# Mamba-2 block with a binary-difference FFN on 8 cores: the last quad of pairs in halves, and the first LayerNorm's rstd applied to the gate and up products

### What is the reference?

```python
# L0_attn: Mamba-2 (128 heads of 64, state 128, 8 groups), x is (2, 512, 512)
proj = x @ in_proj_w.T                      # gate | hBC | dt
hBC = silu(causal_conv1d(hBC, conv_w, conv_b))
Y = (Y_diag + Y_off).reshape(b, s, H, P) + hs * D        # chunked scan, chunks of 128
g = Y.reshape(b, s, INTER) * silu(gate)
gg = g.reshape(b, s, G, INTER // G)         # 8 groups of 1024
gg = gg * rsqrt(mean(gg * gg, -1) + EPS)
attn = (gg.reshape(b, s, INTER) * norm_w) @ out_proj_w.T
x = layernorm(x + attn)                     # the first LayerNorm: x1
# L0_ffn: W = base + mean(|w - base|) * sign(w - base) for W1, W2, W3 (1792 x 512)
h = silu(x @ W1.T) * (x @ W3.T)
x = layernorm(x + h @ W2.T)
```

### What does the change do?

The last quad (pairs 60 to 63) becomes two parts of two pairs. Pairs 60 and 61 stay in `ps_off` and `ps_diag`; the sums of pairs 62 and 63 go to halves of `ps_proj[1]` and `ps_gate`. VectorE reads and gates the first part within step 65 (where two units of `form` stood; those of step 66 go as well) and the second behind the loop. TensorE transposes the first part between `project_out(56)` and `project_out(57)`, the second behind `project_out(61)`. Squares and scaled evictions on ScalarE are by part too, and `mean_square` of the last group adds a third term. Three units of `form` now stand between this `mean_square` and the last `out_add`. In the first LayerNorm VectorE subtracts the mean alone from `x1`; GpSimd's rstd goes to a column of its own and is used as `scale` of the gate's Silu and as the scalar of the `up` product and of the last residual.

```diff
@@ -20,6 +20,7 @@
 PPG = PAIRS // G
 QP = 4
 QUADS = PAIRS // QP
+PARTS = QUADS + 1
 HPQ = 2 * QP
 HPG = 2 * PPG
 TAPS = 4
@@ -116,7 +117,7 @@
     par = sb("par", [P, PAIRS, PV])
     bcp = sb("bcp", [P, G, 2, TAPS + 1])
     dtp, tiny, neg_half, ln = sb("dtp", [P, 2]), sb("tiny", [P, 8]), sb("neg_half", [P, 1]), sb("ln", [P, 10])
-    ssq, ssv, rs = sb("ssq", [P, QUADS]), sb("ssv", [P, G]), sb("rs", [P, G])
+    ssq, ssv, rs = sb("ssq", [P, PARTS]), sb("ssv", [P, G]), sb("rs", [P, G])
     f_raw2 = sb("f_raw", [P, 2 * 2 * FN])
     f_raw = [f_raw2[:, i * 2 * FN:(i + 1) * 2 * FN].rearrange("p (t n) -> p t n", t=2) for i in range(2)]
     dist, dist3, coeff = sb("dist", [P, 3 * FU]), sb("dist3", [P, 3]), sb("coeff", [P, 3])
@@ -141,7 +142,8 @@
     w_late = x_tok2[:, 0:(W13 - MIDDLE) * FN].rearrange("p (u n) -> p u n", n=FN)
     w_down = attn[:, 0:FU * FN]
     w_down_u = w_down.rearrange("p (u n) -> p u n", n=FN)
-    x1, x1T = outacc, conv[0][:, :].rearrange("p (k n) -> p k n", k=KD)
+
+    x1, rstd, x1T = outacc, ln[:, 9:10], conv[0][:, :].rearrange("p (k n) -> p k n", k=KD)
     h = w_raw3[:, 0:FF]
     f_gate = [w_raw3[:, FF + i * FN:FF + (i + 1) * FN] for i in range(2)]
     hT = f_raw2[:, 0:FT * P].rearrange("p (t n) -> p t n", n=P)
@@ -220,10 +222,26 @@
     def out_at(i):
         if i < PAIRS:
             return pairs_at(i, OUT_LAG)
-        return {PAIRS: [PAIRS - OUT_LAG, PAIRS - OUT_LAG + 1], STEPS - 1: [PAIRS - PPG, PAIRS - PPG + 1]}.get(i, [])
+        return {PAIRS: [PAIRS - OUT_LAG, PAIRS - OUT_LAG + 1], STEPS - 1: [PAIRS - PPG + 1]}.get(i, [])
 
     def ps_proj_of(m):
         return (ps_proj[0], ps_proj[1], ps_off)[m % 3] if m < G else ps_proj[m % 2]
+
+
+    def part_of(j):
+        return min(j // QP, QUADS - 1) + (j >= PAIRS - QP // 2)
+
+    def part_pairs(c):
+        first = PAIRS - QP // 2 if c == PARTS - 1 else c * QP
+        return range(first, PAIRS - QP // 2 if c == PARTS - 2 else min(first + QP, PAIRS))
+
+    def part_cols(c):
+        return slice(part_pairs(c)[0] % QP * P, (part_pairs(c)[-1] % QP + 1) * P)
+
+    def part_banks(c):
+        if c < PARTS - 1:
+            return ps_off[:, part_cols(c)], ps_diag[:, part_cols(c)]
+        return ps_proj[1][:, 0:HID // 2], ps_gate[:, 0:HID // 2]
 
     def ps_out_of(j):
         return ps_out if j < PAIRS - PPG else bank[0]
@@ -247,6 +265,7 @@
     SQ_STEP = Y_STEP + 1
     EVICT_STEP = GT_STEP + 1
     MS_STEP = QP + SQ_STEP + 1
+    HALF_STEP = PAIRS - QP // 2 + TOK_LAG
     RS_STEP = MS_STEP + 1
     ADD_STEP = PPG - 1 + OUT_LAG + 1
 
@@ -376,17 +395,20 @@
                 act.wait_ge(g_done, q - 1)
             nc.scalar.activation(sg[q % 2][:, :], ps_gate[:, :], ACT.Silu).then_inc(sg_done, 1)
 
-        def square(q):
-            act.wait_ge(g_done, q + 1)
-            nc.scalar.activation(junk[:, :], g[q % 2][:, :], ACT.Square, accum_out=ssq[:, q:q + 1]).then_inc(sq_done, 1)
-
-        def gT_out(q):
-            act.wait_ge(pe_gT, q + 1)
+        def square(c):
+            q, cols = part_pairs(c)[0] // QP, part_cols(c)
+            act.wait_ge(g_done, c + 1)
+            nc.scalar.activation(junk[:, cols], g[q % 2][:, cols], ACT.Square, accum_out=ssq[:, c:c + 1]).then_inc(sq_done, 1)
+
+        def gT_out(c):
+            q = part_pairs(c)[0] // QP
+            act.wait_ge(pe_gT, c + 1)
             if q >= 2:
                 act.wait_ge(pe_out, QP * (q - 1))
-            for i in range(QP):
+            for j in part_pairs(c):
+                i = j % QP
                 last = nc.scalar.activation(gT[q % 2][:, i * P:(i + 1) * P], ps_misc[:, i * P:(i + 1) * P], ACT.Copy,
-                                            scale=norm_w(q * QP + i))
+                                            scale=norm_w(j))
             last.then_inc(gT_done, 1)
 
         def distance(f):
@@ -466,12 +488,15 @@
             if f_unit(i - 2) is not None:
                 distance(f_unit(i - 2))
 
-        gT_out(QUADS - 1)
-        square(QUADS - 1)
+        for c in range(QUADS - 1, PARTS):
+            gT_out(c)
+            square(c)
 
         def f_silu(c):
             act.wait_ge(pe_g, c + 1)
-            nc.scalar.activation(f_gate[c % 2], ps_g[c % 2][:, 0:FN], ACT.Silu).then_inc(gate_done, 1)
+            if c == 0:
+                act.wait_ge(ln_rs, 1)
+            nc.scalar.activation(f_gate[c % 2], ps_g[c % 2][:, 0:FN], ACT.Silu, scale=rstd).then_inc(gate_done, 1)
 
         def h_out(c):
             lo, hi = tiles[c]
@@ -542,23 +567,43 @@
                                     d_b[:, 2 * j:2 * j + 2].unsqueeze(2).to_broadcast([P, 2, HD]),
                                     ALU.mult).then_inc(skip_done, 1)
 
-        def read_sums(q):
-            dve.wait_ge(pe_pair, QP * (q + 1))
-            dve.wait_ge(skip_done, QP * (q + 1))
-            if q >= 1:
-                dve.wait_ge(y_done, q)
-            nc.vector.tensor_tensor(y_diag[:, :], ps_diag[:, :], skip[q % 2][:, :], ALU.add).then_inc(diag_read, 1)
-            dve.wait_ge(ecum_done, 1)
-            nc.vector.tensor_tensor(y_off[:, :].rearrange("p (h d) -> p h d", h=HPQ),
-                                    ps_off[:, :].rearrange("p (h d) -> p h d", h=HPQ),
-                                    ecum_t[:, q * HPQ:(q + 1) * HPQ].unsqueeze(2).to_broadcast([P, HPQ, HD]),
+        def read_sums(c):
+            pairs, cols = part_pairs(c), part_cols(c)
+            off, diag = part_banks(c)
+            n = 2 * len(pairs)
+            dve.wait_ge(pe_pair, pairs[-1] + 1)
+            dve.wait_ge(skip_done, pairs[-1] + 1)
+            if c >= 1:
+                dve.wait_ge(y_done, c)
+            nc.vector.tensor_tensor(y_diag[:, cols], diag, skip[pairs[0] // QP % 2][:, cols], ALU.add).then_inc(diag_read, 1)
+            if c == 0:
+                dve.wait_ge(ecum_done, 1)
+            nc.vector.tensor_tensor(y_off[:, cols].rearrange("p (h d) -> p h d", h=n), off.rearrange("p (h d) -> p h d", h=n),
+                                    ecum_t[:, 2 * pairs[0]:2 * pairs[0] + n].unsqueeze(2).to_broadcast([P, n, HD]),
                                     ALU.mult).then_inc(off_read, 1)
+
+        def gated(c):
+            cols = part_cols(c)
+            dve.wait_ge(off_read, c + 1)
+            dve.wait_ge(diag_read, c + 1)
+            nc.vector.tensor_tensor(y[:, cols], y_off[:, cols], y_diag[:, cols], ALU.add).then_inc(y_done, 1)
+            dve.wait_ge(y_done, c + 1)
+            dve.wait_ge(sg_done, QUADS)
+            if c == QUADS - 1:
+                dve.wait_ge(pe_gT, c - 1)
+                dve.wait_ge(sq_done, c - 1)
+            nc.vector.tensor_tensor(g[(QUADS - 1) % 2][:, cols], y[:, cols], sg[(QUADS - 1) % 2][:, cols],
+                                    ALU.mult).then_inc(g_done, 1)
 
         def mean_square(gi):
             dve.wait_ge(sq_done, 2 * gi + 2)
             nc.vector.tensor_tensor(ssv[:, gi:gi + 1], ssq[:, 2 * gi:2 * gi + 1], ssq[:, 2 * gi + 1:2 * gi + 2],
                                     ALU.add).then_inc(ss_done, 1)
             dve.wait_ge(ss_done, gi + 1)
+            if gi == G - 1:
+                dve.wait_ge(sq_done, PARTS)
+                nc.vector.tensor_tensor(ssv[:, gi:gi + 1], ssv[:, gi:gi + 1], ssq[:, PARTS - 1:PARTS], ALU.add).then_inc(ss_done, 1)
+                dve.wait_ge(ss_done, gi + 2)
             nc.vector.tensor_scalar(ssv[:, gi:gi + 1], ssv[:, gi:gi + 1], 1.0 / (PPG * P), EPS, ALU.mult,
                                     ALU.add).then_inc(ss_eps, 1)
 
@@ -652,10 +697,13 @@
                 nc.vector.tensor_copy(w_tab[:, :, :], ps_off[:, :].rearrange("p (c h) -> p c h", c=NCH)).then_inc(tab_done, 1)
                 dve.wait_ge(tab_done, 1)
             q = quad_at(i, Y_STEP)
-            if q is not None:
+            if q is not None and q < QUADS - 1:
                 read_sums(q)
             if i >= TOK_LAG:
                 by_token(i - TOK_LAG)
+            if i == HALF_STEP:
+                read_sums(QUADS - 1)
+                gated(QUADS - 1)
             if 1 <= i <= PAIRS:
                 conv_taps(G + i - 1)
             gi = group_at(i, MS_STEP)
@@ -677,20 +725,15 @@
                 dve.wait_ge(dist_pe, 1)
                 nc.vector.tensor_scalar(coeff[:, :], ps_misc[:, 0:3], 1.0 / (FF * HID), None, ALU.mult).then_inc(coeff_done, 1)
                 dve.wait_ge(coeff_done, 1)
-            if i >= FORM_FIRST:
+            if FORM_FIRST <= i < HALF_STEP:
                 form(range(2 * (i - FORM_FIRST), 2 * (i - FORM_FIRST) + 2))
 
-        q, first = QUADS - 1, 2 * (STEPS - FORM_FIRST)
-        read_sums(q)
-        dve.wait_ge(off_read, QUADS)
-        dve.wait_ge(diag_read, QUADS)
-        nc.vector.tensor_tensor(y[:, :], y_off[:, :], y_diag[:, :], ALU.add).then_inc(y_done, 1)
-        dve.wait_ge(y_done, QUADS)
-        dve.wait_ge(sg_done, QUADS)
-        nc.vector.tensor_tensor(g[q % 2][:, :], y[:, :], sg[q % 2][:, :], ALU.mult).then_inc(g_done, 1)
+        at = 2 * (HALF_STEP - FORM_FIRST)
```

(63 more changed lines are left out.)

### What does the profiler show before the change?

One profiled execution on the slowest core, in us unless ns is written; L12 is line 12 of the kernel. 1 busy time (PEld: TensorE's weight loads), 2 busy tenths in 40 slices (PEclk: granted clock), 3 DMA queues, 4 the chain that ended last, 5 costly groups with the idle time before them and its releaser, 6 DMA issues.

```text
span 512.3 us, 6908 instructions; the slowest of 8 cores (505.8 to 512.3 us)
## 1 busy us (share of the span) xinstructions
PE 477.9 (93%) x2433; PEld 371.8 (73%) x2433; DVE 355.1 (69%) x534; ACT 319.2 (62%) x549; POOL 309.7 (60%) x178
## 2 busy tenths in 40 slices
PE   1889789999999999999999999999999999886995
PEld 1778678878878888887888887788888778733542
DVE  2688478796766588767857696676688656974841
ACT  3766586868797687669677965796696653310110
POOL 1574577588949777875969595949768652200000
PEclk9999798999999999999999999999999999988999
DMA  7626485438846963776498669965864424457000
GB/s 190 182 83 185 157 277 178 134 115 255 292 145 201 314 228 137 253 267 207 159 318 288 221 189 305 316 217 211 289 225 173 166 79 162 146 166 264 2 0 20
DMA packets 35890, 98.87 MB, mean 193 GB/s; under 512 B 3728, under 2 KB 10256, under 8 KB 34832
## 3 DMA queue, kind: packets, MB, share of 16 engines
q1 hardware_dynamic: 35856, 98.43, 58.9%
HBM read 98.08 MB, written 0.33 MB: 192 GB/s over the span
## 4 chain that ended last, share of the span: by engine, by line
PE 74%; issue 11%; DVE 9%; ACT 3%; DMA 2%; POOL 1%; SPq 0%; POOLq 0%; DVEq 0%; ACTq 0%
PE bank L60 15%; PE bank L61 15%; PE bank L62 14%; PE bank L917 10%; PE bank L891 8%; PE bank L863 5%; PE bank L895 5%; DVE conv L494 3%; DMA attn<-in_xT 2%; PE bank L906 1%; DVE cT L494 1%; DVE attn L596 1%; DVE attn L519 1%; ACT conv L348 1%; PE bank L849 1%
## 5 line engine op out<-in xcount | busy, mean ns | idle before, releaser
L731 POOL TENSOR_TENSOR w_lo<-w_raw,w_hi 128x1024 fp32r<-128x1024 f32 x72 | 184.1, 2558 | 88.2 <-ACT w_hi L343 88.2
L60 PE MATMUL bank<-x_hi,w_hi 128*128 128x512 f32 (+1 forms) x324 | 133.9, 413 | 19.6 <-DVE x_lo L588 10.4
L494 DVE SCALAR_TENSOR_TENSOR conv<-bank,par,conv 128x511 f32<-128x511 f32 (+2 forms) x192 | 143.2, 746 | 10.7 <-ACT conv L348 6.1
L61 PE MATMUL bank<-x_lo,w_hi 128*128 128x512 f32 (+1 forms) x324 | 126.4, 390 | 0.0
L62 PE MATMUL bank<-x_hi,w_lo 128*128 128x512 f32 (+1 forms) x324 | 125.8, 388 | 0.0
L348 ACT ACTIVATE conv<-bank,par 128x512 f32<-128x512 f32 x64 | 49.4, 773 | 59.8 <-PE bank L62 59.8
L60 PEld LDWEIGHTS bank<-x_hi,w_hi 128*128 128x128 f32 x324 | 62.8, 194 | 32.5 <-issue 10.6
L736 POOL TENSOR_TENSOR f_raw<-f_raw 128x448 f32<-128x448 f32 x48 | 73.6, 1534 | 11.6 <-DMA f_raw<-in_w_ffn 11.5
L343 ACT ACTIVATE w_hi<-w_raw 128x1024 fp32r<-128x1024 f32 x72 | 75.5, 1049 | 3.9 <-DMA w_raw<-in_w_tiles 3.9
L534 DVE TENSOR_TENSOR x_tok<-bank,w_tab 128x512 f32<-128x512 f32 x64 | 43.9, 686 | 48.1 <-PE bank L863 48.0
L891 PEld LDWEIGHTS bank<-x_tok,attn 128*128 128x128 f32 x384 | 52.6, 191 | 29.0 <-issue 26.9
(11 more groups left out here) (125 smaller groups left out, 620.7 us busy)
## 6 DMA issues: line engine op xcount, KB each, us to landing
w_raw<-in_w_tiles SPq DMA_DIRECT2D x72, 512.0 KB, 5.0
f_raw<-in_w_ffn SPq DMA_DIRECT2D x48, 448.0 KB, 5.0
wo_raw<-in_w_out SPq DMA_DIRECT2D x58, 256.0 KB, 5.3
attn<-cum_rows SPq DMA_DIRECT2D x8, 1024.0 KB, 7.3
w_early<-in_w_ffn SPq DMA_DIRECT2D x4, 896.0 KB, 8.2
attn<-in_w_ffn SPq DMA_DIRECT2D x4, 896.0 KB, 13.8
w_middle<-in_w_ffn SPq DMA_DIRECT2D x2, 896.0 KB, 6.5
x_tok<-in_w_ffn SPq DMA_DIRECT2D x2, 896.0 KB, 8.1
```

Source lines behind the costliest of these rows:

```text
L60: nc.tensor.matmul(dst, st_hi, mv_hi, start=first, stop=False)
L61: nc.tensor.matmul(dst, st_hi, mv_lo, start=False, stop=False)
L494: return nc.vector.scalar_tensor_tensor(out=acc, in0=src[:, lo - d:lo - d + n], scalar=scale, in1=acc, op0=ALU.mult, op1=ALU.add)
L731: nc.gpsimd.tensor_tensor(w_lo[m % SPLIT][:, :], w_raw[m % RAW], w_hi[m % SPLIT][:, :].bitcast(F32), ALU.subtract).then_inc(w_lo_done, 1)
```

### How fast was the old version?

| | before |
|---|---|
| median of 3 runs | 516.66 us (514.37 to 517.43) |
| profiled execution, its time | 514.07 us |
| its span, slowest core (core 4) | 512.3 us (cores 505.8 to 512.3) |
| PE busy | 477.9 us, 93% of the span |
| DVE busy | 355.1 us, 69% |
| ACT busy | 319.2 us, 62% |
| POOL busy | 309.7 us, 60% |
| mean granted TensorE clock, core 4 | 0.982 |
| HBM | 98.08 MB read, 192 GB/s over the span |

### What was expected?

From the loop's last sums to the FFN, one serial chain over all engines was taken as the bound, no engine being its limit. Savings of 2.4 + 1.2 = 3.6 us gave 513.0 us, range 510.8 to 515.3.

### What happened to the run time?

New time over old: 0.9934, so faster.

| | before | after |
|---|---|---|
| median of 20 runs | 516.10 us | 512.29 us |
| ratio, 95% interval | | 0.9934 [0.9916, 0.9951] |
| profiled execution, its time | 514.07 us | 515.84 us |
| span of its slowest core (core 4 in both) | 512.3 us | 514.1 us |
| spans of the other cores | 505.8 to 511.5 us | 500.3 to 509.2 us |

A forecast was written before the change was run, and what follows sets the result against it.

The forecast's parts named there:

- no difference beyond 1%: Whole kernel: within 1% of the time before, chance 0.83; faster by over 1% 0.13, slower by over 1% 0.04.
- The halves, forecast at 2.4 us: Last sums to last addition: only half the last quad's work stays behind the sums; addition at 459.1 against 461.5, 2.4 us gained.
- The after side: After the change, last sums end near 451.7 and VectorE is free for the last addition only at about 459.1.
- the loss to forming weights: Ahead of the last addition: three units of form, 0.61 us each, on VectorE; 1.2 us lost to form.
- The squares: Behind the last output products: the squares of the second half end near 456.5.
- mean_square's small steps: Between the squares and the units of form: three small instructions of mean_square, 0.6 us.
- the products themselves: Behind the last sums: two output products remain, 1.75 us at full clock, the last ending near 457.9.
- The LayerNorm part, forecast at 1.2 us: Last addition to x1's transposes: GpSimd's power (0.92 us), the step ahead and two handovers leave the path, 1.2 us together.
- The costlier products of the FFN: FFN: the scaled products cost under 0.1 us more on the path.
- The strongest way to end slower: Step 65: VectorE with the first half delays the last pair's tokens, and the FFN runs longer at low clock; about 518 us.
- The clock, left at 1 us either way: On the sum of both parts, 3.6 us: the clock may move it by 1 us either way.

### Why was the prediction right, and which of its terms were off?

The forecast was 513.0 us, 3.6 us less than 516.66, and no difference beyond 1%; measured were 512.29 us and a ratio of 0.9934 [0.9916, 0.9951], 3.4 us less.

**Main cause.** Behind the loop's last step all engines form one serial chain, and both parts of the change take links out of it. Gating and projecting the last quad in halves puts VectorE's passes under TensorE's products: from the read of the last sums to the last addition the profile went from 9.64 to 6.88 us in the mean of the cores, with 0.22 us given back ahead of it by two transposes. Applying rstd behind the FFN's products takes GpSimd's power off the path: 3.52 to 2.27 us from the last addition to the transposes of x1. Each part was run alone: the halves gave 1.7 us (0.4 to 3.1), the LayerNorm part 1.8 us (0.5 to 3.0), and the sum, 3.5 us, agrees with the 3.4 that both gave together. From the first sum of pair 62 to the end the profiles shrank by 4.3 us in the mean of the cores: 3.3 of it are the shorter path, 1.0 TensorE's clock.

**The halves, forecast at 2.4 us: right in the mean, for sizes that partly cancelled.** The prediction took the kernel before from one core, whose last four products took 5.3 us at a reduced clock, and priced the products after the change at full clock without giving a reason why the clock should hold. It did hold, on every core, so a gain of the clock was inside the 2.4 us. On four of the eight cores the four products took 3.67 us before, and there six units of weight forming, not the products, held the last addition, 9.11 us behind the sums. After the change that was 6.88 us on every core. Net of the transposes the gain is 2.01 us on the full-clock cores and about 3.0 on the core that was read, 2.54 us in the mean. That the mean is so near to 2.4 is in part luck. The after side was forecast at 7.4 us (451.7 to 459.1; its own terms, 456.5 for the squares, 0.6 and three units of 0.61, give 458.9): the term off is the loss to forming weights. It was put at 1.2 us; with the three units that stand ahead of the last addition moved behind the centering of x1 the stretch shrank from 6.88 to 6.47 us, by 0.4. The squares ended within 0.2 us of the forecast, but mean_square's small steps took 0.3 us behind them and not 0.6, since the first had run while the squares were awaited, and the products themselves ended 6.4 us behind the sums and not 6.2.

**The order of forming weights, moved along with the halves, was not the gain.** That order alone, in the kernel before, gave a ratio of 1.0001 [0.9974, 1.0027], with 0.6 us saved only on the two cores at full clock.

**The LayerNorm part, forecast at 1.2 us: the path was right, 1.25 us on every core.** The costlier products of the FFN (gate times up, now with rstd) did not eat it: one took 0.69 us in place of 0.62, as forecast under 0.1 us.

**No delay upstream, as forecast.** The strongest way to end slower, put at 518 us, was that VectorE, with the first half's work inside the last steps of the loop, delays the last pair's tokens. It did not: the sums of pair 63 began 0.22 us later, the length of the two transposes put ahead of them.

**The clock, left at 1 us either way, gave about 1 us.** In the kernel before, TensorE idled 1.06 and 1.32 us around the last four transposes, and the products behind them ran in part at the lower clock on 4 of 8 cores; with unread products in these gaps they took 3.67 us on 8 of 8. The halves close the first gap and shorten the second to 0.81 us, and no core of the three profiled kernels that have the halves and leave the gap ahead of x1's transposes open (the whole change, the halves alone, the three units moved: 24 cores) lost its clock there. That is worth 0.53 us in the mean of the cores. The FFN's start depends on the gap ahead of it too. Its first 32 matmuls take 12.29 us at full clock. With 3.56 to 4.18 us of idle ahead of x1's transposes none of 32 cores reached that; with 2.3 to 2.9 us 7 of 24 did; with the gap filled by unread products 8 of 8. The Trainium skill, "TensorE: Matmul & The Clock Gate", section "What's actually happening", says that "the default state is throttled, and activity releases the throttle"; by that rule, the runs agree: unread work alone, in the gap of the changed kernel, kept 12.29 us on all cores. From the transposes of x1 on the change took 0.52 us less in the mean, but that comes from one profile of each kernel, with cores from 45.8 to 48.7 us, so its size is uncertain. The halves alone gave less than their path because the same stretch grew by 0.6 us, with TensorE's matmuls longer.

**What stays open.** What decides among the cores with a short gap is not shown. With the LayerNorm part alone, four of the five cores that idled 2.31 us kept full clock in the FFN, and their products ahead of the gap had run in part at the lower one; with the halves and the three units moved the gap was 2.31 us as well, behind products at full clock, and one of eight did. Nor is the 0.6 us of the halves alone explained: their gap of 3.96 us is hardly longer than the mean of the kernel before (four cores with 3.56, four with 4.18).

The profiles shrank by 4.3 us, and the timed difference is 3.4 us with 4.3 at the edge of its interval. A loss ahead of the last sums is unlikely: where the spans of all cores are known over many runs of both kernels, their mean fell by 2.5 us with the halves alone (1.9 in the profile's stretch from pair 62 on), by 1.9 with the LayerNorm part alone (2.0) and by 5.0 with the three units moved (4.4). But the time is that of the slowest core, and that fell by less, by about 1.7, 1.7 and 4.2 us; why is not shown. And filling the gap in front of the FFN gained 3.5 us more by the ratios (0.9865 [0.9845, 0.9884]), of which that stretch shows 1.5.

### What carries over to other kernels?

At the end of a pipeline, where one block passes through engine after engine, split the last block in two: the engines then overlap, and only half a block remains in series; a factor for each row can go through a linear step and be applied behind it, off the path. Read every core before a stretch is sized: here two kinds of cores had different links at the end of the chain (products at 5.3 us, or weight forming). And look at TensorE's idle gaps on such a path: here they were paid twice, once as waiting and once as slower matmuls behind them (5.3 us in place of 3.67, 13.7 and more in place of 12.29).

### What was not expected of the hardware?

- Short gaps were enough for the lower clock: 1.06 and 1.32 us of idle around 0.66 us of small transposes, on 15 of 24 cores; one gap of 0.81 us behind two transposes was not, on any of 32.
- Clock saved in one place can be lost in the next. With the gaps around the last four transposes filled the last addition came 0.53 us earlier in the mean, the idle behind them grew from 3.56 to 4.18 us on the cores that had been slow, and the stretch from the transposes of x1 on was 0.25 us longer.
- 2.7 us of products that nobody reads, in a gap of 2.72 us, made the changed kernel faster still: 0.9865 in place of 0.9934.
